# First depthwise stage of a 16-image fused convolution kernel: four of nine taps as diagonal products on TensorE

## The diff under test

The last four taps of the first depthwise stage are taken from VectorE's loop. In each image ScalarE writes eight 128x128 diagonal matrices (four taps for each chunk; the identity times the tap's column of weights) into the tile that `tr` had. TensorE multiplies them with the shifted windows of `xp`, summing four taps in each of PSUM banks 4 to 7 (16 products), and VectorE adds the sums to `acc` with one add of 128x1024 for each chunk. The row of sampling weights that was built at `pw`+1 is built at `L2`+6.2, between the last tap left on VectorE and those adds, and the one of `pw`+2 at `pw`+1. Sampling quarter 1 goes from `L2`+2 to `L2`+5, behind the diagonal products, and its result from `pw` to `pw`+1.2.

```diff
--- before.py
+++ after.py
@@ -68,12 +68,13 @@
 
 UNITS = 2 * D
 BUILD_AT = [STEP["gn0"] + 2.3] + [STEP["L0"] + i for i in (1, 2, 4, 6, 8, 11)] + [STEP["L1"] + 4.5, STEP["dyn"] + 0.2] \
-    + [STEP["L2"] + 3.5, STEP["pw"] + 1, STEP["pw"] + 2, STEP["L3"] + 3.5, STEP["ln"], STEP["ln"] + 2, STEP["ln"] + 3,
+    + [STEP["L2"] + 3.5, STEP["L2"] + 6.2, STEP["pw"] + 1, STEP["L3"] + 3.5, STEP["ln"], STEP["ln"] + 2, STEP["ln"] + 3,
        STEP["om"] - 0.1, STEP["om"] + 4]
 SECOND_HATS_AT = STEP["dyn"] + 1
 FIRST_BAND_AT = STEP["om"] + 6
-SAMPLE_AT = [STEP["L1"] + 1.1, STEP["L2"] + 2, STEP["L3"] + 2, STEP["om"] + 5]
-RESULT_AT = [STEP["dyn"] + 1.1, STEP["pw"], STEP["ln"] - 1, STEP["end"]]
+SAMPLE_AT = [STEP["L1"] + 1.1, STEP["L2"] + 5, STEP["L3"] + 2, STEP["om"] + 5]
+RESULT_AT = [STEP["dyn"] + 1.1, STEP["pw"] + 1.2, STEP["ln"] - 1, STEP["end"]]
+LATE_TAPS = 4
 POINTERS_AT, PLACES_AT, VALUES_AT, TURNED_AT, MIXED_AT = (STEP["L0"] + i for i in (1.5, 4.5, 8.5, 9.5, 11.5))
 
 
@@ -177,6 +178,7 @@
         tr = work[:, K * N:K * N + N]
         e = tr[:, 0:K * C].rearrange("p (k n) -> p k n", k=K)
         et = tr[:, K * C:2 * K * C].rearrange("p (k n) -> p k n", k=K)
+        diagonals = tr.rearrange("p (k t n) -> p k t n", k=K, t=LATE_TAPS)
         pwm = tr[:, 0:K * C].rearrange("p (k n) -> p k n", k=K)
         tmp = work[:, 3 * N:4 * N].rearrange("p (b n) -> p b n", b=2)
         ranked = work[:, 0:TOP * FOUND].rearrange("p (j r) -> p j r", j=TOP)
@@ -238,6 +240,8 @@
         s_dw0 = sem("s_depthwise_first_tap")
         s_w = sem("s_kernel_psum")
         s_wu = sem("s_kernel_used")
+        s_diag = sem("s_depthwise_diagonals")
+        s_dwp = sem("s_depthwise_late_taps_psum")
         s_dw = sem("s_depthwise_done")
         s_h = sem("s_h_relu")
         s_pwm = sem("s_pruned_pointwise_weights")
@@ -557,6 +561,17 @@
 
                 yield STEP["L2"] + 1
                 group_stats(f * 5 + 4, 4)
+                yield STEP["L2"] + 4
+                pe.wait_ge(s_diag, f * K + K)
+                pe.wait_ge(s_norm, f * 4 + 3)
+                pe.wait_ge(s_wu, (f + 1) * 2 * K * TAPS)
+                for k in range(K):
+                    for h in range(2):
+                        for i in range(LATE_TAPS):
+                            tap = TAPS - LATE_TAPS + i
+                            mm = pe.matmul(bank(4 + 2 * k + h), diagonals[:, k, i, :], shifted(xp, k, tap // 3, tap % 3, h * HR, HR),
+                                           start=(i == 0), stop=(i == LATE_TAPS - 1))
+                    mm.then_inc(s_dwp, 1)
                 yield STEP["pw"]
                 pe.wait_ge(s_h, f * 2 + 2)
                 pe.wait_ge(s_pwm, f * 2 + 2)
@@ -770,7 +785,8 @@
                 def depthwise(dst, w, start, before):
 
                     ve.wait_ge(s_dw0, before + 2)
-                    for tap in range(1, TAPS):
+                    late = LATE_TAPS if w == "dw2" else 0
+                    for tap in range(1, TAPS - late):
                         for k in range(K):
                             o = dst[:, k, :].rearrange("p (h w) -> p h w", h=H)
                             last = vec.scalar_tensor_tensor(out=o, in0=shifted(xp, k, tap // 3, tap % 3),
@@ -782,6 +798,12 @@
                                 link(last)
                         if tap % 2 == 0:
                             yield start + tap // 2
+                    if late:
+                        yield start + 3
+                        for k in range(K):
+                            ve.wait_ge(s_dwp, f * K + k + 1)
+                            vec.tensor_tensor(dst[:, k, :], dst[:, k, :], ps[:, 4 + 2 * k:6 + 2 * k, :].rearrange("p b n -> p (b n)"),
+                                              ALU.add).then_inc(s_dw, 1)
 
                 yield STEP["gn0"]
                 ve.wait_ge(s_x, f * 16 + 16)
@@ -1287,6 +1309,11 @@
                 keep_xv(3, 4)
                 yield from group_norm(2, STEP["L2"])
                 first_tap(acc, "dw2", None, 3)
+                ac.wait_ge(s_w, (f + 1) * 2 * K * TAPS)
+                for k in range(K):
+                    for i in range(LATE_TAPS):
+                        last = act.activation(diagonals[:, k, i, :], ident, ACT.Copy, scale=col("dw2", k * TAPS + TAPS - LATE_TAPS + i))
+                    last.then_inc(s_diag, 1)
                 yield STEP["pw"] - 2
                 for k in range(K):
                     ac.wait_ge(s_dw, f * 2 + k + 1)
```

## What the kernel has to compute

```python
h = lax.conv_general_dilated(x, dw_w, window_strides=(1, 1), padding=((1, 1), (1, 1)), feature_group_count=C_IN, dimension_numbers=dn)
h = h + dw_b[None, :, None, None]
h = jax.nn.relu(_bn(h, bn1_g, bn1_b, bn1_m, bn1_v))
h = _prune(h, DW_THRESH)          # channels whose maximum is under 4.0 become zero
h = lax.conv_general_dilated(h, pw_w, window_strides=(1, 1), padding=((0, 0), (0, 0)), dimension_numbers=dn)
h = h + pw_b[None, :, None, None]
h = jax.nn.relu(_bn(h, bn2_g, bn2_b, bn2_m, bn2_v))
h = _prune(h, PW_THRESH)
```

## Where the time went without the edit

| | us |
|---|---|
| median of 3 runs | 6136.41 (6131.53 to 6136.68) |
| the profiled execution, its own time | 6134.27 |
| its span in the trace | 6132.4 |
| VectorE (DVE) busy | 5269.1 (86%) |
| TensorE (PE) busy | 2854.9 (47%) |
| ScalarE (ACT) busy | 1331.2 (22%) |
| GpSimd (POOL) busy | 422.2 (7%) |
| multiply-adds of the first depthwise stage, L776 into `work`, x256 | 327.5, mean 1285 ns |
| adds of 128x1024, L838, x256 | 313.6, mean 1225 ns |
| share of VectorE in the chain that ended last | 72% |
| share of TensorE in that chain | 13% |
| mean granted TensorE clock, share of full speed | 0.739 |

### Profiler output for the unedited kernel

How to read it: one execution, slowest core, us unless ns; L and a number is a source line. 1 busy time by engine, 2 the same in 40 slices (tenths; PEclk the granted TensorE clock), 3 DMA queues, 4 the chain that set the end, 5 groups by cost and what they waited for, 6 DMA issues and landing times.

```text
span 6132.4 us, 43325 instructions
## 1 busy us (share of the span) xinstructions
PE 2854.9 (47%) x15026; PEld 1623.8 (26%) x15026; DVE 5269.1 (86%) x6291; ACT 1331.2 (22%) x1441; POOL 422.2 (7%) x293
## 2 busy tenths in 40 slices
PE   4442454545345453543545445454544545445233
PEld 2221222223222222322222232222322232232122
DVE  5689899898988989898898989989899898989961
ACT  1311222222122211312221122222212221122210
POOL 0000100001010000100000010000101000010000
PEclk9676676877768777776868678686776878777666
DMA  8101323232322313332241322323232231332253
GB/s 382 50 22 40 99 77 92 69 122 53 91 79 76 113 54 97 99 86 80 68 121 51 91 90 81 101 69 105 71 89 79 77 112 49 96 102 78 83 142 105
DMA packets 619820, 558.08 MB, mean 91 GB/s; under 512 B 463760, under 2 KB 545680, under 8 KB 615632
## 3 DMA queue, kind: packets, MB, share of 16 engines
q1 hardware_dynamic: 615616, 547.85, 29.5%
q0 software_dynamic: 3984, 7.45, 0.5%
HBM read 279.33 MB, written 275.78 MB: 91 GB/s over the span
## 4 chain that ended last, share of the span: by engine, by line
DVE 72%; PE 13%; issue 6%; ACT 5%; POOL 1%; DMA 1%; SPq 1%; DVEq 0%; POOLq 0%; ACTq 0%
DVE spread L1114 9%; DVE partial L1104 9%; DVE spread L1104 6%; DVE qx L776 5%; DVE work L776 5%; DVE partial L1123 5%; DVE partial L1122 5%; DVE work L838 5%; DVE work L829 4%; PE ps L485 4%; PE ps L596 3%; DVE stats L747 2%; PE ps L666 2%; DVE work L889 2%; PE ps L655 1%
## 5 line engine op out<-in xcount | busy, mean ns | idle before, releaser
L553 PE MATMUL ps<-work,w2x 128*128 128x512 f32 x1152 | 558.0, 614 | 174.9 <-DVE work L829 163.8
L1114 DVE TENSOR_TENSOR spread<-spread,partial 128x1344 f32<-128x1344 f32 x384 | 625.2, 1628 | 13.3
L1104 DVE TENSOR_TENSOR partial<-haty,hatx 128x1344 f32<-128x1344 f32 x384 | 596.6, 1554 | 5.6
L1104 DVE TENSOR_TENSOR spread<-haty,hatx 128x1344 f32<-128x1344 f32 x288 | 447.6, 1554 | 77.0 <-ACT qx L1275 64.4
L666 PE MATMUL ps<-samp,wout 128*128 128x256 f32 x1024 | 316.2, 463 | 329.6 <-ACT samp L1347 310.2
L1238 ACT ACTIVATE xp<-x,small 128x1024 f32<-128x1024 f32 x128 | 152.4, 1239 | 1338.4 <-POOL small L1372 1338.4
L485 PE MATMUL ps<-qx,work 128*128 128x512 f32 x512 | 271.6, 690 | 313.1 <-DVE work L855 312.4
L829 DVE SCALAR_TENSOR_TENSOR work<-ps,cols,qx 128x512 f32<-128x512 f32 x576 | 403.2, 746 | 14.3 <-PE ps L553 5.5
L596 PE MATMUL ps<-wts,work 128*128 128x432 f32 x512 | 221.6, 598 | 383.8 <-ACT work L1320 383.8
L485 PE MATMUL ps<-xp,wts 128*128 128x512 f32 x640 | 339.1, 678 | 87.7 <-ACT xp L1238 59.2
L1122 DVE TENSOR_TENSOR partial<-spread 128x576 f32<-128x576 f32 x288 | 344.6, 1196 | 23.0 <-DVE spread L1114 0.4
(11 more groups left out here) (231 smaller groups left out, 4986.2 us busy)
## 6 DMA issues: line engine op xcount, KB each, us to landing
band<-taps_dram SPq DMA_DIRECT2D x512, 384.0 KB
taps_dram<-partial SPq DMA_DIRECT2D x1280, 48.0 KB
near<-img_dram SPq DMA_DIRECT2D x256, 128.0 KB
img_dram<-band SPq DMA_DIRECT2D x6, 4096.0 KB, 40.8
taps_dram<-band SPq DMA_DIRECT2D x6, 4096.0 KB, 86.9
om_now<-om SPq DMA_DIRECT2D x32, 576.0 KB, 9.1
om_dram<-om SPq DMA_DIRECT2D x32, 576.0 KB, 9.6
x<-x_in SPq DMA_DIRECT2D x16, 1024.0 KB, 10.2
```

Source lines behind the costliest of these rows:

```text
L553: pe.matmul(bank(4 + i % 4), w2x[:, half, tap, :], tr[:, h * HALF:(h + 1) * HALF], start=True, stop=True).then_inc(s_w, 1)
L1104: return build(vec.tensor_tensor(o, haty[:, :, 3 * i:3 * i + 3, :].rearrange("p e j a -> p j e a"), cells, ALU.mult))
L1114: done = build(vec.tensor_tensor(skew, skew, spare, ALU.add))
```

## Expected

VectorE was taken to set the pace: 8.0 us less work an image, but a later pointwise product and a 3 us wait left 4.4 us. Over 15 images that is 66 us, giving 6070 us, range 6025 to 6110.

## Measured

Faster: a run takes 1.6% less time than it did.

The changed kernel takes 6036.24 us, the median of four runs (6035.47 to 6040.66), against 6133.97 us before on the same chip. The ratio is 0.9843, with a 95% interval of 0.9826 to 0.9860: faster by 1.6%, or 98 us.

The account below looks back on a forecast made before the run.

Parts of the forecast that it names:

- What made it faster: First taps to pointwise reduction: VectorE loses eight multiply-adds, gets two adds of 1.22 us, 8.0 us less an image.
- What had to hold for it: Between taps and adds: a moved 7.2 us build covers 14 to 17 us of diagonals, leaving about a microsecond's wait.
- the wait behind the adds: Behind the adds: VectorE, free at 2693, waits 3 us for the last ReLU near 2696, leaving 4.4 us an image.
- The strongest other side: TensorE's low clock and a late weight band cost VectorE 10 us an image, giving 6165 us; slower had chance 0.08.
- Image 0: First image: no builds to hide the diagonal products, so it gains nothing.

## Review

### Why the prediction was right in total, and where it missed

The prediction was 6070 us (6025 to 6110), faster, by 4.4 us in each of 15 images. Measured were 6036 us. The gain is half as large again as forecast, 98 us instead of 66. It is inside the range although two terms of the sum were off, one by 3 us an image and one by 1.6 us the other way, so that part of the agreement is luck.

Below, the stage is the stretch of an image from the last add of the dynamic convolution to the last step of the pruned layer, 62.6 us before and 56.4 us now in most images. The rest of the cycle is what lies between that step and the same add of the next image. A build is the computation of one row of sampling weights on VectorE.

**What made it faster.** VectorE bounds the kernel in this stage. It lost eight multiply-adds of 1.31 us each and got two adds of 1.22 us, 8.0 us less in an image. With the sampling quarter back in its old place, ahead of the diagonals, this is exactly what shows: the stage takes 54.55 us instead of 62.63, and the launch 6023 us. The new order without the diagonals took 6186 us, 50 us over the 6136 of the kernel before. So the removed work is the cause of the gain, and the order alone makes none. One part of the order is needed for it all the same, as the next step shows.

**What had to hold for it.** The diagonal products take 15.4 us and end 17.7 us after the first tap. VectorE has 10.5 us of taps left, and the moved build of 7.2 us fills the rest. The prediction put their end 1.5 us later (2676 on its clock, where 2674.5 was measured), and expected a wait of about a microsecond in each image; it is 6.5 us in the whole launch, nearly all of it in image 0, which has no build there. With the build back behind the masked weights VectorE waited 5.65 us in an image and the launch took 6135 us, as much as before the change. This step was right, and it carries the result.

**The term that was mis-sized: the wait behind the adds.** The prediction let TensorE's sampling (7 us), output product (5 to 7) and pointwise product (7 to 9.6) follow the diagonals and had VectorE, free at 2693, wait 3 us for the last ReLU at 2696. The measured times, moved to the same clock (42.4 us later, by the start of the taps):

| | predicted | measured |
|---|---|---|
| diagonals end | 2676 | 2674.5 |
| sampling ends | 2683 | 2679.4 |
| pointwise product starts | 2688 | 2685.0 |
| last ReLU is ready | 2696 | 2692.9 |
| VectorE is free | 2693 | 2692.9 |

So 1.5 us are the diagonals' earlier end and 2 us the sampling, which took 5.1 us and not 7; the output product with the wait ahead of it took 5.6 us instead of the 5 in the sum, which gives about half a microsecond back. The pointwise product took 7.0 us, the lower of its two figures, and only with that one does the prediction's own 2696 come out. The 7 us of the sampling came from the kernel before, where its first 2 us had a granted clock of 0.50. Behind 15 us of diagonals the granted clock is 1.00 (2.4 GHz) throughout:

```profile
2620.00:2632.00 12.00, 12.00 (x30) 5.27 (x29) 11.70 (x10) 0.00 (x0) 0.00 (x0) 1.00 0.00 1
...
2638.00:2643.00 5.00, 4.79 (x21) 4.10 (x22) 4.89 (x7) 0.15 (x1) 0.00 (x0) 1.00 0.66 180
...
2643.00:2650.00 7.00, 6.66 (x16) 2.66 (x14) 6.77 (x6) 2.64 (x4) 0.00 (x0) 1.00 0.85 236
```

Those are three stretches of the changed kernel (us, busy us of PE, PEld, DVE, ACT, POOL, then granted clock, DMA share, GB/s). In the kernel before the pointwise product began like this, at 0.50 (1.2 GHz):

```profile
2682.00:2687.00 5.00, 4.56 (x6) 2.01 (x7) 4.96 (x7) 0.77 (x1) 0.00 (x0) 0.50 0.18 56
```

The last ReLU was ready 36.0 us after the first tap, just as VectorE came free (36.1), and the 3 us of waiting were 0. The added work paid for part of itself by making the work behind it faster. For the pointwise product the diagonals are not needed for that: in the kernel with the new order and no diagonals it took 7.03 us too, directly behind the output product. The Trainium skill says of this clock, in "TensorE: Matmul & The Clock Gate", section "What's actually happening": "the default state is throttled, and activity releases the throttle." The granted clocks here, 0.50 at the start of the pointwise product after its gap of 17 us and 1.00 behind the diagonals, agree.

**The term that was missed: GpSimd.** The prediction had no term for it. With the sampling moved, VectorE's small one-hot instruction no longer stands between the group norm and the 4.35 us multiplication of `hatx`. GpSimd's power instruction took 0.73 us before:

```profile
2647.57 0.73 POOL L1368 TENSOR_TENSOR small<-small,cst 128x2 f32<-128x2 f32 x1 [62.56 <-DVE small L763]
```

Now it starts after the multiplication has begun, takes 4.74 us and ends 0.6 us behind it; the product that needs it comes after that. VectorE's wait ahead of the taps grew from 0.71 to 2.30 us, which takes 1.6 of the 8.0 us away. That is the difference between 8.0 and the 6.3 us of a middle image, to within 0.2 us. But it was not simply there to be had: with the one-hot instruction put back first the wait was 0.69 us again and the launch took 6035 us, the same, because TensorE's chain was then the longer one by 0.9 us, and the rest of the cycle, for a reason that stays open, was 0.55 us longer.

**The strongest other side** was that the low clock and a late band of weights would cost VectorE 10 us an image. Neither came: the diagonals had a granted clock of 0.50 in their first 2 us, 0.76 in the next two and 1.00 from there on, and TensorE waited for the loads of the band and its image rows 103.5 us in the launch, 110.4 before.

**Image 0** was forecast to gain nothing and gained 0.9 us. The rest of the cycle was left out of the sum; it gave 7.6 us in the launch, and 3 went back at its end.

### What to carry to other kernels

When work goes from the engine that bounds a stage to an idle one, ask first what the bounding engine does while the moved work runs: here one build of 7.2 us between the last tap and the adds is worth the whole gain of 98 us. Move nothing that needn't move: the same kernel with the sampling quarter left where it was took 6023 us, 13 us less than the changed one. Take the durations of TensorE's following work at the clock that it will have behind the new work, not at that of the old trace. And look at what a moved small instruction stood between: here it gave another engine the time to get its short instruction through. The trace of the kernel before already showed the price: in 15 of its images GpSimd's power instruction of another group norm takes 4.73 us beside a multiplication of `hatx` of the same size (once at 2476.09 us, with the multiplication from 2475.92 to 2480.27). Whether that one costs time was not tested.

### What the runs showed of the hardware that had not been expected

- A GpSimd instruction of 128x2 elements that starts during VectorE's `TENSOR_TENSOR` of 128x4032, with two operands in SBUF, does not end before that one ends (0.6 us after it for the power, 0.05 us for the product). Power and product take 0.73 and 3.68 us if the power gets ahead of it, 4.74 and 1.01 if it doesn't. In the kernel before the power takes 4.74 us as well in image 1, which has no one-hot instruction in front, and 0.73 in images 2 to 15. The Trainium skill states the contention in "GPSIMD Engine Reference", section "8. Key points": GpSimd shares its interfaces to SBUF with VectorE and contends with instructions of VectorE that have two inputs in SBUF. The trace agrees, with 4.74 us against 0.73.
- The pointwise product of 16 records takes 9.63 us after a gap of 17 us and 7.03 us directly behind other products, even where those ran at the low clock for their first 4 us.
- The same 32 records of diagonals took 15.4 to 16.3 us, by how long the low clock lasted at their start. Where two chains are within a microsecond, this decides which one ends last.
